# First loads of an eight-core transformer kernel in another order, with the rotary table and the weights in parts

## The edit

The queue now issues the first modulation weights, the tokens of batch 0, the query half of the weights (128 KB), then the modulation vectors, identity, vectors, the tokens of batches 2 and 1, the query half of the rotary table as 4 DMAs, the turned vectors, the key half of the weights, the value and output matrices, the key half of the table as 4 DMAs, the masks and the rest. Each part has a semaphore of its own, and the regrouping is two instructions. All tables of turns are new, in both halves of the program; there are 55 stages `stay_warm` instead of 70, and the late loads are issued after the stacking of batch 1 instead of before that of batch 0.

```diff
-                 (w[:, :, :].rearrange("p m e -> p (m e)"), I["w0"], in_w), (g.vec[:, :], I["vec"], in_vec),
-                 (rope[:, :, :].rearrange("p m s -> p (m s)"), I["rope0"].rearrange("(r n) m s -> n r (m s)", n=QUAD), in_rope),
+                 (w[:, 4:6, :].rearrange("p m e -> p (m e)"), I["w0"][:, 4 * D:6 * D], in_w), (g.vec[:, :], I["vec"], in_vec),
+                 (w[:, 0:2, :].rearrange("p m e -> p (m e)"), I["w0"][:, 0:2 * D], in_wq),
...
+                 (w[:, 2:4, :].rearrange("p m e -> p (m e)"), I["w0"][:, 2 * D:4 * D], in_wk)]
...
+        def load_rope(of_k, arrived):
+            def stage(_, p):
+                by_group = I["rope0"].rearrange("(r n) m s -> n r m s", n=QUAD)
+                for n in range(QUAD):
+                    sp.dma_start(rope[n * GROUP:(n + 1) * GROUP, 2 * of_k:2 * of_k + 2, :],
+                                 by_group[n, :, 2 * of_k:2 * of_k + 2, :]).then_inc(arrived, 16)
+            return stage
...
-            (load(0), 0, (0,)),
-            (load(1), 0, (1,)),
-            (load(2), 0, (7,)),
...
-            (stack, 0, (15, 18, 22, 28,)),
...
-            (load_late, 0, (14,)),
+            (load(0), 0, (3,)),
+            (load(1), 0, (0,)),
+            (load(2), 0, (1,)),
+            (load(3), 0, (4,)),
+            (load(4), 0, (11,)),
+            (load(5), 0, (5,)),
+            (load(6), 0, (2,)),
+            (load(7), 0, (9,)),
+            (load(8), 0, (7,)),
+            (load(9), 0, (13,)),
+            (load(10), 0, (6,)),
+            (load(11), 0, (14,)),
+            (stack, 0, (17, 20, 25, 31,)),
...
+            (load_late, 0, (23,)),
+            (load(14), 0, (10,)),
+            (load_rope(0, in_rope), 0, (8,)),
+            (load_rope(1, in_rope_k), 0, (12,)),
...
         def proj_k(b, p):
             after(pe, s_rope, b, 4, 2)
+            if b == 0:
+                after(pe, s_wqk, 1)
...
         def proj_v(b, p):
             after(pe, s_rope, b, 4)
+            if b == 0:
+                pe.wait_ge(in_w, 16)
...
                 if b == 0:
-                    dve.wait_ge(in_rope, 32)
+                    dve.wait_ge((in_rope, in_rope_k)[j], (5, 4)[j] * 16)
...
-        def regroup(_, p):
-            act.wait_ge(in_w, 16)
-            nc.scalar.activation(wqk[:, :, :].rearrange("p m (n r) -> p m n r", n=QUAD),
-                                 w[:, 0:4, :].rearrange("p m (r n) -> p m n r", n=QUAD), ACT.Identity).then_inc(s_wqk, 1)
+        def regroup(of_k, p):
+            act.wait_ge((in_wq, in_wk)[of_k], 16)
+            nc.scalar.activation(wqk[:, 2 * of_k:2 * of_k + 2, :].rearrange("p m (n r) -> p m n r", n=QUAD),
+                                 w[:, 2 * of_k:2 * of_k + 2, :].rearrange("p m (r n) -> p m n r", n=QUAD),
+                                 ACT.Identity).then_inc(s_wqk, 1)
```

More of the change, by code:

```diff
@@ L226, in block0_attention @@
     y = sb("y0", [P, 2, S])
-    in_c, in_first, in_mod, in_vec, in_ident, in_w, in_rope, in_mask = (
-        sem("in_" + n) for n in "c first mod vec ident w rope mask".split())
+    in_c, in_first, in_mod, in_vec, in_ident, in_wq, in_wk, in_w, in_rope, in_rope_k, in_mask = (
+        sem("in_" + n) for n in "c first mod vec ident wq wk w rope rope_k mask".split())
     in_x = [sem(f"in_x{b}") for b in range(B)]
@@ L494, in tensor @@
         return (
[L495 to L541, removed]
+            (first_modulations, 0, (13,)),
@@ new lines, in tensor @@
+            (xT, 0, (11, 19, 45, 95,)),
+            (proj_q, 0, (16, 21, 57, 98,)),
+            (out_bias, 0, (30,)),
+            (proj_k, 0, (17, 24, 63, 109,)),
+            (proj_v, 0, (18, 27, 83, 129,)),
+            (scores(0), 0, (28, 66, 101, 156,)),
+            (scores(1), 0, (29, 69, 105, 157,)),
+            (scores(2), 0, (31, 70, 108, 160,)),
+            (scores(3), 0, (33, 73, 114, 163,)),
+            (scores(4), 0, (34, 77, 116, 167,)),
+            (neg_t(0), 0, (35, 74, 115, 170,)),
@@ new lines, in tensor @@
+            (scores(5), 0, (36, 78, 118, 168,)),
+            (neg_t(1), 0, (38, 82, 123, 180,)),
+            (scores(6), 0, (37, 80, 126, 171,)),
+            (scores(7), 0, (39, 84, 130, 176,)),
+            (scores_t(0), 0, (44, 86, 125, 183,)),
+            (scores(8), 0, (41, 85, 132, 186,)),
+            (scores_t(1), 0, (46, 90, 127, 184,)),
+            (scores(9), 0, (42, 93, 135, 189,)),
+            (scores_t(2), 0, (47, 91, 133, 192,)),
+            (scores_t(3), 0, (48, 102, 140, 197,)),
@@ new lines, in tensor @@
+            (neg_t(2), 0, (51, 96, 145, 193,)),
+            (scores(10), 0, (43, 94, 136, 195,)),
+            (scores_t(4), 0, (58, 103, 144, 198,)),
+            (scores(11), 0, (56, 100, 139, 196,)),
+            (scores_t(5), 0, (60, 106, 148, 202,)),
+            (values(0), 0, (53, 97, 149, 200,)),
+            (scores_t(6), 0, (67, 107, 158, 205,)),
+            (back(0), 0, (59, 99, 151, 204,)),
+            (values(1), 0, (64, 110, 155, 213,)),
+            (neg_t(3), 0, (62, 104, 153, 207,)),
@@ new lines, in tensor @@
+            (scores_t(7), 0, (68, 111, 162, 209,)),
+            (back(1), 0, (65, 113, 164, 221,)),
+            (scores_t(8), 0, (71, 112, 165, 210,)),
+            (values(2), 0, (79, 117, 174, 227,)),
+            (scores_t(9), 0, (72, 119, 166, 218,)),
+            (scores_t(10), 0, (75, 122, 173, 219,)),
+            (back(2), 0, (81, 120, 177, 230,)),
+            (scores_t(11), 0, (76, 124, 178, 225,)),
+            (values(3), 0, (87, 131, 187, 233,)),
+            (back(3), 0, (89, 137, 190, 235,)),
@@ L542, in tensor @@
+            (modulations, 0, (22,)),
+            (out_t, 0, (134, 146, 194, 237,)),
+            (proj_o, 0, (138, 150, 203, 240,)),
+            (y_t, 0, (143, 161, 208, 243,)),
+            (stay_warm, 0, (0, 1, 2, 3, 4, 5, 6, 7, 8, 9, 10, 12, 14, 15, 20, 23, 25, 26, 32, 40, 49, 50, 52, 54, 55, 61, 92, 121, 128, 141, 142, 147, 181, 185, 217, 224, 229, 242, 250, 253, 267, 274, 276, 277, 280, 282, 283, 285, 287, 288, 292, 294, 299, 301, 302,)),
         )
@@ L673, in vector @@
         return (
[L674 to L702, removed]
+            (ones_columns, 0, (10,)),
+            (silu_c, 0, (2,)),
+            (first_modulations, 0, (3,)),
+            (measure, 0, (0, 4, 5, 11,)),
+            (normalise, 0, (1, 8, 9, 42,)),
+            (out_bias, 0, (18,)),
+            (rotate(0), 0, (6, 13, 29, 52,)),
@@ new lines, in vector @@
+            (rotate(1), 0, (7, 14, 30, 56,)),
+            (masks, 0, (12,)),
+            (maxima(0), 0, (15, 33, 51, 74,)),
+            (maxima(1), 0, (16, 34, 53, 75,)),
+            (maxima(2), 0, (17, 35, 54, 76,)),
+            (maxima(3), 0, (19, 36, 57, 77,)),
+            (maxima(4), 0, (20, 37, 58, 79,)),
+            (maxima(5), 0, (21, 38, 59, 84,)),
+            (maxima(6), 0, (22, 41, 61, 85,)),
+            (maxima(7), 0, (23, 43, 62, 91,)),
+            (maxima(8), 0, (24, 44, 63, 92,)),
@@ new lines, in vector @@
+            (maxima(9), 0, (25, 46, 64, 93,)),
+            (maxima(10), 0, (26, 47, 65, 98,)),
+            (maxima(11), 0, (27, 50, 70, 99,)),
+            (divide(0), 0, (28, 49, 71, 100,)),
+            (divide(1), 0, (32, 55, 78, 112,)),
+            (divide(2), 0, (39, 60, 88, 117,)),
+            (divide(3), 0, (45, 66, 94, 119,)),
+            (modulations, 0, (31,)),
+            (gated_bias, 0, (40,)),
+            (add, 0, (67, 80, 103, 123,)),
+            (stats, 0, (68, 83, 108, 124,)),
@@ L744, in gpsimd @@
         return (
[L745 to L761, removed]
+            (clear, 0, (0, 9,)),
+            (inverse_root, 0, (1, 2, 3, 6,)),
+            (add_terms, 0, (4, 7, 16, 33,)),
+            (low_half, 0, (5, 8, 17, 34,)),
+            (blocked(0), 0, (10, 24, 38, 54,)),
+            (blocked(1), 0, (11, 25, 39, 55,)),
+            (blocked(2), 0, (12, 26, 40, 57,)),
+            (blocked(3), 0, (13, 27, 41, 58,)),
+            (blocked(4), 0, (14, 28, 43, 60,)),
+            (blocked(5), 0, (15, 29, 44, 62,)),
+            (blocked(6), 0, (18, 30, 46, 66,)),
+            (blocked(7), 0, (19, 31, 47, 67,)),
+            (blocked(8), 0, (20, 32, 48, 68,)),
+            (blocked(9), 0, (21, 35, 50, 69,)),
+            (blocked(10), 0, (22, 36, 52, 71,)),
+            (blocked(11), 0, (23, 37, 53, 72,)),
+            (deviation, 0, (42, 51, 65, 77,)),
         )
     def scalar(act):
-        def regroup(_, p):
-            act.wait_ge(in_w, 16)
-            nc.scalar.activation(wqk[:, :, :].rearrange("p m (n r) -> p m n r", n=QUAD),
-                                 w[:, 0:4, :].rearrange("p m (r n) -> p m n r", n=QUAD), ACT.Identity).then_inc(s_wqk, 1)
+        def regroup(of_k, p):
[3 more added lines that the diff above has]
+                                 ACT.Identity).then_inc(s_wqk, 1)
         def modulations(_, p):
@@ L862, in scalar @@
-            (exps(11), 0, (29, 53, 82, 110,)),
-            (copy_pv(3), 0, (32, 56, 86, 115,)),
```

(174 more changed lines are left out.)

251 lines of the change are left out of this document (62 added, 189 removed).

## What the kernel has to compute

```python
mod = (_silu(L0_c) @ L0_wmod).reshape(L0_c.shape[0], 6, 1, -1)
sa, ca, ga, sb, cb, gb = (mod[:, i] for i in range(6))
h = _layernorm(x, axis=-1) * (1 + ca) + sa
# attention, 16 heads of 8, causal, window 128
q = apply_rope(proj(Wq, bq)) * Dh ** (-0.5)
k = apply_rope(proj(Wk, bk))
v = proj(Wv, bv)
probs = softmax(where(blocked, -inf, q @ k.T))
x = x + ga * ((probs @ v) @ Wo.T + bo)
# then a mixture of 8 experts; then a recurrent block and two layers of local attention
```

## Baseline

| | before |
|---|---|
| time, median of 3 runs | 410.24 us (409.46 to 412.83) |
| profiled execution | 409.23 us |
| its span, slowest core (7) | 407.5 us |
| spans of the 8 cores | 398.8 to 407.5 us |
| mean granted TensorE clock of the cores | 0.927 to 0.957 |
| PE, DVE, ACT, POOL busy | 83%, 67%, 64%, 47% |
| chain that ended last | PE 43%, DVE 22%, issue 12%, POOL 8%, ACT 8%, DMA 4% |

### Profiler output for the unedited kernel

The page is one execution under the profiler, slowest core; times in us unless marked ns, Lnnn a source line. Parts: engine busy times, 40 slices in busy tenths (PEclk is TensorE's granted clock), DMA queues, the critical chain, the costliest instruction groups (busy, mean ns, idle before and its releaser), DMA issues.

```text
span 407.5 us, 8456 instructions; the slowest of 8 cores (398.8 to 407.5 us)
## 1 busy us (share of the span) xinstructions
PE 340.1 (83%) x2968; PEld 252.8 (62%) x2968; DVE 273.4 (67%) x680; ACT 262.0 (64%) x632; POOL 190.2 (47%) x222
## 2 busy tenths in 40 slices
PE   4187788999999979978668689899989777999995
PEld 1154556666777657655455467678967555777884
DVE  3326655565866554577989999653698998855265
ACT  1130154365668675568879898989443799988832
POOL 3133145173435434244764866642455685635420
PEclk9565999999999995799989999999988999899999
DMA  5712020101000810001005003110012120011001
GB/s 109 173 44 74 6 71 29 62 2 68 13 2 7 264 29 0 1 2 39 13 15 168 14 2 101 41 41 2 14 39 80 45 60 2 2 40 40 2 2 51
DMA packets 16565, 18.03 MB, mean 44 GB/s; under 512 B 3730, under 2 KB 13196, under 8 KB 16524
## 3 DMA queue, kind: packets, MB, share of 16 engines
q1 hardware_dynamic: 16524, 17.49, 15.0%
HBM read 7.46 MB, written 0.52 MB: 20 GB/s over the span
## 4 chain that ended last, share of the span: by engine, by line
PE 43%; DVE 22%; issue 12%; POOL 8%; ACT 8%; DMA 4%; SPq 1%; DVEq 0%; POOLq 0%; ACTq 0%
DVE l_mx L2091 3%; PE bank L1942 3%; DMA x_tok<-in_x 3%; PE bank L1891 3%; DVE l_ss L2066 2%; DVE l_ra L2057 2%; PE bank L1835 2%; ACT l_probs L2306 2%; PE bank L439 2%; PE bank L1876 2%; PE bank L460 2%; DVE l_qkT L2083 2%; POOL l_qk L2201 2%; DVE l_rb L2061 2%; PE bank L175 2%
## 5 line engine op out<-in xcount | busy, mean ns | idle before, releaser
L2306 ACT ACTIVATE l_probs<-bank,l_negm,l_rn 128x128 f32<-128x128 f32 x128 | 56.7, 462 | 1.6 <-DVE l_negm L2095 1.4
L2217 POOL TENSOR_TENSOR l_probs<-l_probs,l_rec 128x512 f32<-128x512 f32 x32 | 33.5, 1056 | 34.5 <-DVE l_rec L2103 34.5
L728 POOL TENSOR_SCALAR_AFFINE_SELECT a_probs<-a_probs 128x512 f32<-128x512 f32 x48 | 29.9, 643 | 40.1 <-ACT a_probs L804 39.8
L2201 POOL TENSOR_TENSOR l_qk<-l_ra,l_rb 128x512 f32<-128x512 f32 x32 | 40.8, 1279 | 13.9 <-DVE l_rb L2061 13.8
L645 DVE TENSOR_REDUCE a_negm<-bank 128x2 fp32r<-128x512 f32 (+1 forms) x48 | 32.0, 687 | 15.4 <-PE bank L395 9.3
L1751 PE MATMUL bank<-l_wsplit,l_hsplit 128*128 128x512 f32 x96 | 31.2, 442 | 2.9 <-DVE l_rb L2061 2.6
L804 ACT ACTIVATE a_probs<-bank 128x512 f32<-128x512 f32 x48 | 26.8, 594 | 9.8 <-PE bank L439 9.5
L1805 PE MATMUL bank<-ident,l_qk 128*128 128x128 f32 x128 | 20.0, 278 | 15.7 <-DVE l_qkT L2083 14.6
L2091 DVE TENSOR_REDUCE l_mx<-bank 128x4 f32<-128x512 f32 x32 | 21.8, 681 | 13.9 <-PE bank L1835 13.8
L1805 PEld LDWEIGHTS bank<-ident,l_qk 128*128 128x128 f32 x128 | 14.2, 141 | 21.0 <-issue 9.5
L2306 ACT ACTIVATION_READ_ACCUMULATOR l_probs<-bank,l_negm,l_rn 128x1 f32 x128 | 26.7, 209 | 0.0
(11 more groups left out here) (271 smaller groups left out, 953.9 us busy)
## 6 DMA issues: line engine op xcount, KB each, us to landing
l_hv<-l_hsplit SPq DMA_DIRECT2D x8, 256.0 KB, 2.4
l_ve<-l_v SPq DMA_DIRECT2D x8, 256.0 KB, 3.2
a_k_dense<-a_qk_halves SPq DMA_DIRECT2D x12, 128.0 KB
a_q_apart<-a_qk_halves SPq DMA_DIRECT2D x48, 32.0 KB
l_wqkv<-in_wqkv SPq DMA_DIRECT2D x2, 768.0 KB, 5.4
l_hs<-l_h SPq DMA_DIRECT2D x8, 128.0 KB, 2.0
l_ve<-l_v SPq DMA_DIRECT2D x8, 128.0 KB, 3.1
l_w<-in_w SPq DMA_DIRECT2D x2, 341.0 KB, 5.0
```

What stands on the lines that cost most here:

```text
L728: nc.gpsimd.affine_select(heads, heads, [[0, QUAD], [later, P]], ALU.is_ge, 0.0, base=0, channel_multiplier=-later).then_inc(s_keep, 1)
L2201: nc.gpsimd.tensor_tensor(qk[:, p, c, :, :], ra[:, c % 2, :, :], rb[:, c % 2, :, :], ALU.add).then_inc(s_sum, 1)
L2217: nc.gpsimd.tensor_tensor(probs[:, c, :, :], probs[:, c, :, :], rec[:, p, c, :].unsqueeze(2).to_broadcast([P, PAIRS, P]), ALU.mult).then_i ...
L2306: last = nc.scalar.activation(probs[:, c, k, :], sbank[c % 2][:, k * P:(k + 1) * P], ACT.Exp, bias=negm[:, p, c, k:k + 1], scale=rn[:, p, ...
```

## Measured

The edit saved 3.2% of the run time.

| | before | after |
|---|---|---|
| time, median | 409.85 us (408.73 to 412.83) | 396.32 us (395.93 to 397.47) |
| ratio of the times | | 0.968, 95% interval 0.965 to 0.972 |
| profiled execution, its span | 409.23 us, 407.5 us | 397.47 us, 395.4 us |
| spans of the 8 cores in it | 398.8 to 407.5 us | 386.7 to 395.4 us |
| median core of it: first stacking, end | 29.1 us, 401.2 us | 19.2 us, 392.3 us |

The change took 13.5 us off, 3.2%.

The account below looks back on a forecast made before the run. It took the kernel's start to be bound by the loads and their order. Minus 8.9, plus 0.6, minus 1.3 made about minus 9.6 us at the first stacking; with 1.5 us given back it forecast 402 us, range 396.5 to 408.

Parts of the forecast that it names:

- the tokens land at 6.5 instead of 15.35 us, which takes 8.9 us off: Kernel start: batch 0's tokens, issued second instead of eighth, land at 6.5 us, so first statistics start about 8.9 us sooner.
- half of the regrouping comes onto the path, plus 0.6 us: Between modulation and query projection: half of the 1.11 us regrouping now stands there, adding 0.6 us.
- the three warm-up matmuls are gone, minus 1.3 us: Between query and key projections: three warm-up matmuls of 1.28 us vanish, taking 1.3 us off.
- The sum at the first stacking: At the first stacking DMA: minus 8.9 plus 0.6 minus 1.3, about minus 9.6 us.
- what is needed later is no limit: Later first loads: about 1.49 MB up to the table's key half in at about 12.3 us, some 3 us before key rotation.
- the 15 stacking DMAs and the rest of the chain follow unchanged: After the first stacking: the 15 stacking DMAs and the remaining chain follow unchanged.
- 1.5 us given back for later stages: Later stages: 1.5 us of the gain is lost, since their orders are all new and other waits come last.
- The strongest way to the other side: Later stages: new orders leave TensorE waiting, fewer warm-ups its clock lower; costing 14 us gives 415 us; slower by over 1%: 0.06.

## Afterwards

### Why the prediction had the direction right and the size too small

The prediction said 402 us, in a range of 396.5 to 408 us; measured were 396.32 us, 0.2 us under its lower edge. The range was set from the 410.24 us known then; as a ratio its edge is 0.967 and the measured 0.968 lies just inside. It forecast 8 us and 13.5 us came.

**The main cause of the outcome is the loads, not the new turns.** With only the changed loads in the old kernel the time was 399.52 us, 2.7% less than before (interval 2.1 to 3.2%), and with only the new turns it was 408.88 us against 409.6 us, a difference of 0.3% whose interval holds zero. The loads alone bring the first stacking of the median core from 29.1 to 18.4 us and its end from 401.2 to 391.7 us; with the new turns as well it is 19.2 and 392.3 us.

**Within the loads two things work, the order and the way in which the table is cut.** "Turns" are the places of the other engines' stages in their fixed lists; they are old where not said. The first column of numbers is the median core's first stacking, the second the time with its ratio to before.

| loads | first stacking | time, ratio |
|---|---|---|
| old order, whole (before) | 29.1 us | 409.85 us |
| old order, table as 4 DMAs of 32 partitions | 25.6 us | 405.72 us, 0.990 |
| old order, tokens of batch 0 third | 27.7 us | 409.75 us, 1.000 |
| new order, weights and table in parts | 18.4 us | 399.52 us, 0.973 |
| old order, whole, new turns | 30.6 us | 408.88 us, 0.997 |
| new order, whole weights and table, new turns | 23.5 us | 401.36 us, 0.977 |
| the same, table as 4 DMAs of 32 partitions | 21.5 us | 398.62 us, 0.970 |
| new order, weights and table in parts, new turns (the change) | 19.2 us | 396.32 us, 0.968 |

The single table DMA over four groups of partitions kept only 3.2 to 3.8 of its 4 KB packets going at a time on each core and lasted from about 4.5 us to 12.3 to 14.1 us; what was issued behind it landed late. Cut into one DMA for each group, with the same bytes and the same place in the queue, 8 to 11 of its packets ran at a time, and in the old kernel the tokens behind it were in at 11.2 us instead of 15.1 us.

The trace also has the times at which the parts of each load reported that they had landed. In the kernel before, the table and the small load of the turned vectors, which has the same four-group pattern, reported in eight parts together, four for each, apart from a count right behind each issue; the weights and the tokens, issued behind them, reported in 16. Of the tokens' 16 parts twelve were in by 10.1 to 10.5 us on every core, and the last four came at 13.4 to 16.1 us; of the weights' parts on core 7 twelve were in by 9.7 us and the last four at 13.9 to 14.7 us, just when the table's four reported (12.8 to 13.9 us, the turned vectors' included). With the table in four loads the gap was gone: all 16 parts of the tokens were in by 10.1 to 11.7 us. So four of the 16 parts of each load behind the table were held up with it, and the wait for a load ends only with its last part. The Trainium skill, DMA: Bandwidth & Descriptors, section "Why a DMA increments its semaphore by 16 and not by 1", states that a DMA runs on the largest number of engines up to 16 that divides the outermost dimension of both access patterns. By that rule, the old pattern, whose outermost source dimension is the 4 groups, runs on 4 engines, and one of 32 rows on 16. The trace agrees: four parts reported against 16, and under 4 packets at a time against 8 to 11. The numbers of the engines stand in no record here.

The place in the order is worth more than the cut: cutting the table moved the median core's first statistics from 15.1 to 11.2 us, and the whole change, with the tokens second, moved them to 3.9 us. In the time, the cut alone in the old order gave 1.0%, and the new order with whole loads and the new turns 2.3%. What the last two lines of the table still differ by is mostly the weights: in one DMA of 384 KB ahead of the modulation vectors they put the modulation of the median core at 10.7 us, and in parts at 8.6 us.

**The step "the tokens land at 6.5 instead of 15.35 us, which takes 8.9 us off" was wrong in its size and in what it priced.** The statistics started at 3.42 us, 11.9 us sooner. The estimate divided the bytes ahead by the rate of the old queue, 39 GB/s in the first 5 us; the new one moved 95 GB/s. But the tokens no longer end the wait: the modulation waits for the modulation vectors, which land at 5.6 us, for ScalarE's table load (1.28 us) and for the first modulation matmuls (0.98 us). It starts at 9.03 instead of 19.51 us, and that is the term, 10.5 us. The step also gave the place in the queue as the only reason for the late landing; 3.9 of the 15.1 us came from the uncut table, as the kernel with that cut alone showed.

**The step "half of the regrouping comes onto the path, plus 0.6 us" held.** Between the modulation's end and the query projection lie 0.7 us now and 0.1 us before.

**The step "the three warm-up matmuls are gone, minus 1.3 us" was wrong.** These are matmuls on zeros that stood between the projections of queries and keys. From the start of the query rotation to that of the key rotation 3.05 us passed before and 3.04 us after. TensorE has to wait there for VectorE to read the bank (0.88 us), which hid most of the warm-ups, and they held the key projection up by only 0.36 us (it started at 23.48 us, and the query rotation had ended at 23.12 us). Without them the projection started 0.05 us behind the rotation, but took 2.09 us instead of 1.78 us. A piece that stands on the chain with its whole length is not a piece whose removal gives that length.

**The sum at the first stacking was right by two errors that cancel, which is luck.** Forecast were 9.6 us, measured 9.85 us on core 7 and 9.9 us on the median core: 1.6 us too little at the modulation, 1.3 us too much at the warm-ups. The step "what is needed later is no limit" also held for the table in halves, since both rotations wait for TensorE (the key half of the table had landed at 13.3 us on core 7, the forecast was 12.3 us, and the key rotation started at 15.4 us); with a whole table in one DMA it would not have held, as the 3.49 us wait for it showed.

**The step "the 15 stacking DMAs and the rest of the chain follow unchanged" held in length, not in path.** From the first stacking to the first maxima the median core took 15.3 us before and after. But on core 7 after, the chain there runs over VectorE's columns of ones (1.28 us) and TensorE's modulation matmuls (4.06 us), which the new lists put there; with the loads alone it took 17.0 us.

**The term that was mis-sized in the end is "1.5 us given back for later stages".** In the two profiled executions the median core gave back 1.0 us (9.9 us at the first stacking, 8.9 us at the end), but the metric is the slowest core, and it gained 12.1 us: 8.9 us of the median core and 3.2 us by which the slowest core came closer to it, for which the prediction had no term. In the profiled execution of before the three slowest cores (406.1 to 407.5 us) had TensorE's clock at its lower level (1.2 GHz) for 13.7 to 17.1 us from about 151 us on, where the other five had 3.4 us at a time at most between 45 and 190 us. After, the longest such stretch between 45 us and the end was 13.7 us, and the slowest core is 3.1 us above the median core instead of 6.3 us. Over the runs the slowest core lay on average 5.5 us above the median core before (4.5 us in a second series) and 3.3 us after. With the loads alone it was 3.9 us and with the turns alone 3.5 us, so it is tied to neither part alone. How much of it the clock makes is open too: after, the core with the 13.7 us stretch had one of the shorter spans (390.5 us), and no run changed the clock alone.

**The strongest way to the other side did not come.** The new orders did not leave TensorE waiting longer: with the turns alone the time stayed as it was, and with both parts TensorE is busy 85% of the span instead of 83%. What the turns add once the loads are early is not settled. The intervals of the loads alone (0.973) and of the whole change (0.968) overlap, but no run of the first (398.05 to 400.94 us) was as fast as any of the second (395.93 to 397.47 us); they were not timed beside each other. On the median core of the profiled executions the turns gave 0.4 us at the first maxima (35.2 against 34.8 us) and nothing at the end (391.7 against 392.3 us).

### What to carry to other kernels

When a load lands late, look at how the DMAs ahead of it are spread as well as at how many bytes they hold: here one pattern with 4 as its outermost dimension cost 1% of the whole kernel, and cutting it along that dimension was a cheap cure; the order was worth more. A load moved forward pays only when everything that the in-order lists ask for before the next step moves with it; the tokens alone, 10 us sooner, took 1.4 us off the first stacking and nothing measurable off the time. In a kernel whose eight cores differ by 9 us, price the median core by the chain, and give the slowest core's distance from it a term and a width of its own.

### What the runs showed of the hardware that was not expected

A 512 KB load kept 3.2 to 3.8 of its packets going at a time with the four groups as the outermost source dimension and 8 to 11 as four loads, issued over 1.8 us instead of 0.74 us. The one load reported its landing in four parts, and the 128 KB of tokens behind it, in 16 parts, had twelve of them by 10.1 to 10.5 us and the last one only at 14.5 to 16.1 us.

A granted clock of 1.00 in a row is not always the full clock (2.4 GHz). In the profiled execution of the kernel with the new turns alone, the stretches of core 4 show 1.00 and those of core 0 show 0.50 (third number from the right); first core 4's, then core 0's:

```profile
30.00:40.00 10.00, 6.17 (x23) 5.15 (x24) 4.53 (x12) 1.80 (x4) 1.24 (x2) 1.00 0.20 69
...
30.00:40.00 10.00, 6.89 (x27) 5.87 (x28) 3.81 (x12) 1.10 (x3) 0.81 (x1) 0.50 0.21 72
```

The query projection of batch 1 inside this stretch, again core 4, then core 0:

```profile
34.92 2.07 PE L361 MATMUL bank<-a_hT,a_wqk 128*128 128x256 f32 x4 [0.23 <-ACT a_hT L783]
...
34.20 2.07 PE L361 MATMUL bank<-a_hT,a_wqk 128*128 128x256 f32 x4 [0.23 <-ACT a_hT L783]
```

And the same four matmuls in the kernel before, core 7, first in a stretch at 0.50, then in the chain in one at 1.00:

```profile
30.56 2.07 PE L361 MATMUL bank<-a_hT,a_wqk 128*128 128x256 f32 x4 [0.66 <-ACT a_hT L778]
...
42.92 1.13 PE bank L361 x4
```

Core 4's matmuls took as long as those at the lower level (1.2 GHz). Its trace has no record of the clock before 44.7 us, and without a record the row shows 1.00. So these two cores, which both took 15.4 us from the first stacking to the first maxima (30.5 to 45.9 us and 29.8 to 45.2 us), do not show what the clock is worth there, and the mean clocks of 0.979 to 0.986 that cores 4, 6 and 7 of this execution show are too high.
